# Routing tables built column by column, the router's last turns in other banks, and rounds and loads in another order

## What was changed

The tables are built by one `tensor_scalar` for each of 32 columns (`row_entry`: compare with the tile, then multiply with the row number; `in_slot`: compare with the slot), instead of by whole-table operations with broadcast operands; `iota_p` becomes f16. The tile mask `in_tile` is still needed for the table of probabilities and is made later. The last batch's router turns go to the four banks `pX` instead of two banks `pB` by turns, and numbers and places of the filler matmuls are changed. `second_weight_max` is cut in chunks and moved within the rounds. Splits of expert 0's weights move from round 0 to later places, GpSimd's `second_scale_c` also waits for `s_inv`, and loads of experts 2, 4 and 7 are reordered.

```diff
-        iota_p = small("iota_p", P)
+        iota_p = sb("iota_p", [P, P], F16)
+        def turn_bank(b, t):
+            return pB[t % 2] if b < B - 1 else pX[t]
 ...
@@ SyncE, loads @@
             def load_cT(b):
-                wait(sp, "ac_s", b)
+                wait(sp, "ac_s", KI * b)
 ...
             load_c(B - 1)
-            load_w(sp, 2)
+            load_w(sp, 2, (0,))
             load_residual(B - 1)
+            load_w(sp, 2, (1,))
 ...
-            load_w(sp, 4, (1, 0))
+            load_w(sp, 4, (1,))
             wait(sp, "xn2_s", T * B)
             sp.dma_start(xn2_rows[...], xn2).then_inc(s["xn2_out_s"], 16)
+            load_w(sp, 4, (0,))
             load_w(sp, 5, (1,))
+            load_w(sp, 7)
@@ GpSimd, second_scale_c @@
                 wait(g, "c_in_s", 16 * (b + 1))
+                if b + 1 < B:
+                    wait(g, "sinv_s", b + 2)
@@ VectorE @@
-            def second_weight_max(b):
+            def second_weight_chunk(b, k):
 ...
-                v.tensor_reduce(ac[:, :], cT_in, X, ALU.max, apply_absolute_value=True).then_inc(s["ac_s"], 1)
+                v.tensor_reduce(ac[:, k:k + 1], cT_in[:, k, :], X, ALU.max, apply_absolute_value=True).then_inc(s["ac_s"], 1)
+
+            def second_weight_ratio(b):
 ...
+            def second_weight_max(b):
+                for k in range(KI):
+                    second_weight_chunk(b, k)
+                second_weight_ratio(b)
@@ VectorE, rounds @@
                 if r == B:
-                    split_low_piece(0, 1)
+                    split_low_piece(0, 0)
 ...
                 second_out(r - 2, 1)
+                if r > 1:
+                    second_weight_chunk(r, 0)
                 second_out(r - 2, 2)
                 second_stats(r - 2, range(1))
                 second_out(r - 2, 3)
-                second_stats(r - 2, range(1, T))
+                second_stats(r - 2, range(1, T - 1))
+                if r > 1:
+                    second_weight_chunk(r, 1)
+                second_stats(r - 2, range(T - 1, T))
                 second_norm(r - 2)
+                if r > 1:
+                    second_weight_ratio(r)
 ...
                 first_gate(r - 1, 2)
+                if r == B:
+                    split_low_part(0, 1, 0)
 ...
                 first_out(r - 1, 3)
+                if r == B:
+                    split_low_part(0, 1, 1)
+                if r == 1:
+                    second_weight_max(1)
                 second_col_max(r - 1, 0)
 ...
                 if r == 0:
                     first_smooth(0)
-                    split_low_piece(0, 0)
-                else:
-                    second_weight_max(r)
                 second_shift(r - 2)
@@ VectorE, tables @@
-            step(v.tensor_tensor(in_tile, iota_tb, tile_b, ALU.is_equal))
-            v.tensor_tensor(row_entry, in_tile, row_b, ALU.mult)
+            for j in range(J):
+                v.tensor_scalar(row_entry[:, j, :], iota_t[:, :], tile_flat[:, j:j + 1], row_flat[:, j:j + 1],
+                                ALU.is_equal, ALU.mult)
             v.wait_ge(s["init_s"], 16)
-            for k in range(TOPK):
-                slot_b = slot_of[:, k, :].rearrange("p (j a) -> p j a", a=1).to_broadcast([P, NTOK, P])
-                v.tensor_tensor(in_slot[:, k * NTOK:(k + 1) * NTOK, :], iota_pb, slot_b, ALU.is_equal
-                                ).then_inc(s["table_free"], 1)
+            for j in range(J):
+                last = v.tensor_scalar(in_slot[:, j, :], iota_p[:, :], slot_flat[:, j:j + 1], None, ALU.is_equal)
+                if j % NTOK == NTOK - 1:
+                    last.then_inc(s["table_free"], 1)
 ...
             split_low_part(3, 1, 1)
+            step(v.tensor_tensor(in_tile, iota_tb, tile_b, ALU.is_equal))
             for n_v, src in enumerate((p_hi[:, :, :], prob_lo)):
@@ ScalarE @@
                 if r == 0:
-                    split_high_piece(0, 0)
                 first_scale_x(r, range(KD))
                 first_broadcast(r)
                 if r == 0:
-                    split_high_piece(0, 1)
+                    split_high(0)
 ...
             act.activation(ex, gap, ACT.Exp).then_inc(s["exp_s"], 1)
-            load_w(act, 7)
@@ TensorE, router_turn @@
-                if t < 2:
+                if b == B - 1:
+                    wait(pe, "a_s", T * B)
+                elif t < 2:
                     wait(pe, "y_s", T * b + T - t)
@@ TensorE, rounds @@
                 if r == B + 1:
-                    keep_clock(pA[0], 10)
+                    keep_clock(pA[0], 14)
                 second_turn_rows(r - 2)
+                if r == B + 1:
+                    keep_clock(pA[0], 3)
                 second_turn_weights(r - 2)
+                if r == B + 1:
+                    keep_clock(pA[0], 3)
 ...
                 if r == B + 1:
-                    keep_clock(pA[0], 4)
+                    keep_clock(pA[0], 9)
 ...
+                else:
+                    router_turn(r - 2, 0)
+                    keep_clock(pH[1], 3)
+                    router_turn(r - 2, 1)
+                    router_product(r - 2, 0)
+                    router_turn(r - 2, 2)
+                    router_product(r - 2, 1)
+                    router_turn(r - 2, 3)
+                    router_product(r - 2, 2)
+                    keep_clock(pA[0], 1)
+                    router_product(r - 2, 3)
 ...
@@ TensorE, tables @@
-            keep_clock(pA[0], 14)
+            keep_clock(pA[0], 10)
             pe.wait_ge(s["used_s"], 1)
 ...
-            keep_clock(pA[0], 28)
 ...
```

More of the change, by code:

```diff
@@ L126, in build_program @@
         ws_max, w_sc, w_rq = small("ws_max", T), small("w_sc", T), small("w_rq", T)
-        ac, ac_c, ac_r, aa = small("ac", KI), small("ac_c", KI), small("ac_r", KI), small("aa", KI)
+        ac, ac_c, ac_r, aa = small("ac", KI), small("ac_c", KI), small("ac_r", 2, KI), small("aa", KI)
         ratio2, s2_raw, s2_col, s2_inv = small("ratio2", KI), small("s2_raw", KI), small("s2_col", KI), small("s2_inv", KI)
@@ L649, in second_weight_max @@
                 wait(v, "cT_in_s", 16 * (b + 1))
-                v.tensor_reduce(ac[:, :], cT_in, X, ALU.max, apply_absolute_value=True).then_inc(s["ac_s"], 1)
-                wait(v, "ac_s", b + 1)
+                v.tensor_reduce(ac[:, k:k + 1], cT_in[:, k, :], X, ALU.max, apply_absolute_value=True).then_inc(s["ac_s"], 1)
+            def second_weight_ratio(b):
+                if b not in range(B):
+                    return
+                wait(v, "ac_s", KI * (b + 1))
                 v.tensor_scalar(ac_c[:, :], ac[:, :], EPS, None, ALU.max).then_inc(s["acc_s"], 1)
                 wait(v, "acc_s", b + 1)
-                v.reciprocal(ac_r[:, :], ac_c[:, :]).then_inc(s["acr_s"], 1)
+                v.reciprocal(ac_r[:, b % 2, :], ac_c[:, :]).then_inc(s["acr_s"], 1)
+            def second_weight_max(b):
+                for k in range(KI):
+                    second_weight_chunk(b, k)
+                second_weight_ratio(b)
             def second_col_max(b, k):
@@ L670, in second_ratio @@
                 wait(v, "acr_s", b + 1)
-                v.scalar_tensor_tensor(out=ratio2[:, :], in0=aa_w[:, :], scalar=EPS, in1=ac_r[:, :],
+                v.scalar_tensor_tensor(out=ratio2[:, :], in0=aa_w[:, :], scalar=EPS, in1=ac_r[:, b % 2, :],
                                        op0=ALU.max, op1=ALU.mult).then_inc(s["ratio2_s"], 1)
@@ L877, in _ @@
             iota_tb = iota_t[:, :].rearrange("p (a t) -> p a t", a=1).to_broadcast([P, J, NT])
-            step(v.tensor_tensor(in_tile, iota_tb, tile_b, ALU.is_equal))
-            row_b = row_no.rearrange("p k i -> p (k i)").rearrange("p (j a) -> p j a", a=1).to_broadcast([P, J, NT])
-            v.tensor_tensor(row_entry, in_tile, row_b, ALU.mult)
-            iota_pb = iota_p[:, :].rearrange("p (a m) -> p a m", a=1).to_broadcast([P, NTOK, P])
+            tile_flat, slot_flat, row_flat = (m.rearrange("p k i -> p (k i)") for m in (tile_of, slot_of, row_no))
+            for j in range(J):
+                v.tensor_scalar(row_entry[:, j, :], iota_t[:, :], tile_flat[:, j:j + 1], row_flat[:, j:j + 1],
+                                ALU.is_equal, ALU.mult)
             v.wait_ge(s["init_s"], 16)
-            for k in range(TOPK):
-                slot_b = slot_of[:, k, :].rearrange("p (j a) -> p j a", a=1).to_broadcast([P, NTOK, P])
-                v.tensor_tensor(in_slot[:, k * NTOK:(k + 1) * NTOK, :], iota_pb, slot_b, ALU.is_equal
-                                ).then_inc(s["table_free"], 1)
+            for j in range(J):
+                last = v.tensor_scalar(in_slot[:, j, :], iota_p[:, :], slot_flat[:, j:j + 1], None, ALU.is_equal)
+                if j % NTOK == NTOK - 1:
+                    last.then_inc(s["table_free"], 1)
             ends_b = n_ends[:, :].rearrange("p (a e) -> p a e", a=1).to_broadcast([P, NT, E])
@@ L1140, in second_rows @@
                 wait(act, "router", b)
```

(36 more changed lines are left out.)

## What the kernel has to compute

```python
x = x + tanh(g_xattn) * expert(layernorm(x), gate_up, down)   # one SmoothQuant int8 pair of products for each batch
x = x + tanh(g_ffn) * moe(layernorm(x), Wg, W1, W2, W3)       # 8 experts, each token goes to 2 of them

def smooth_quant_linear(x, w):
    s = sqrt(max(amax_cols(x), EPS) / max(amax_cols(w), EPS))
    xs, ws = x / s, w * s
    x_scale, w_scale = amax_rows(xs) / 127, amax_rows(ws) / 127
    return round(xs / x_scale) @ round(ws / w_scale).T * x_scale * w_scale.T

def moe(x):
    top, index = top_k(x @ Wg.T, 2);  probs = softmax(top)
    return sum over e of w[e] * (silu(x @ W1[e].T) * (x @ W2[e].T)) @ W3[e].T
```

## The kernel as it stood

| What | us |
|---|---|
| Median of 3 runs (460.94 to 461.29) | 460.94 |
| The profiled execution's own time | 456.32 |
| Its span | 454.6 |
| Router's last products and turns on TensorE | 175.49 to 184.0 |
| Experts picked, tile and slot worked out, on VectorE | 184.0 to 192.9 |
| Tables on VectorE | 192.94 to 200.3 |
| First product of the expert loop on TensorE | about 207 |
| Second tile's first product | 213.0 |
| Loop over tiles | to the end |

### One profiled run, no edit

How to read it: one execution, slowest core, us unless ns; L and a number is a source line. 1 busy time by engine, 2 the same in 40 slices (tenths; PEclk the granted TensorE clock), 3 DMA queues, 4 the chain that set the end, 5 groups by cost and what they waited for, 6 DMA issues and landing times.

```text
span 454.6 us, 8719 instructions
## 1 busy us (share of the span) xinstructions
PE 401.2 (88%) x2571; PEld 253.3 (56%) x2572; DVE 270.2 (59%) x551; ACT 245.9 (54%) x419; POOL 187.7 (41%) x200
## 2 busy tenths in 40 slices
PE   7689778979868977968999999999999999999991
PEld 2375555755745746525555556666666666665650
DVE  4687999998898685798977233333333333333220
ACT  1485595796788872655475344444444444444430
POOL 2040553346355134015466444444444444444222
PEclk9969999899899896769999999999999999999998
DMA  7866538495067276793686978878778878778633
GB/s 277 349 265 248 184 136 275 161 406 175 15 207 299 83 252 277 243 345 112 94 140 114 135 122 138 135 130 140 135 136 137 138 138 137 129 131 132 94 48 46
DMA packets 58539, 77.96 MB, mean 171 GB/s; under 512 B 41553, under 2 KB 41553, under 8 KB 54545
## 3 DMA queue, kind: packets, MB, share of 16 engines
q1 hardware_dynamic: 45792, 47.60, 36.3%
q0 software_dynamic: 8736, 20.45, 26.3%
q10 hardware_dynamic: 3984, 9.57, 5.6%
HBM read 49.04 MB, written 18.87 MB: 149 GB/s over the span
## 4 chain that ended last, share of the span: by engine, by line
PE 50%; DVE 18%; DMA 11%; ACT 9%; issue 5%; POOL 4%; SPq 1%; POOLq 1%; ACTq 0%; DVEq 0%
PE pH L1538 25%; PE pY L1562 13%; DMA rows<-x_in,turn_ix 5%; POOL w_hi L456 3%; DMA w_stage<-wexp 3%; PE pB L1549 2%; PE pY L1421 2%; PE pB L1429 2%; ACT w_hi L1003 2%; DMA xn<-xn_rows,turn_ix 2%; DVE ax L583 2%; ACT xn L1017 1%; DVE xs_max L607 1%; ACT w_hi L1033 1%; DVE x_st L551 1%
## 5 line engine op out<-in xcount | busy, mean ns | idle before, releaser
L1538 PE MATMUL pH<-w_hi,a 128*128 x416 | 101.6, 313 | 1.8 <-DVE a L912 1.8
L1562 PE MATMUL pY<-w_hi,first_space 128*128 x234 | 76.0, 379 | 2.6 <-ACT first_space L1223 1.6
L1538 PE MATMUL pH<-w_lo,a 128*128 x208 | 65.0, 313 | 0.0
L492 POOL DMA_INDIRECT rows<-x_in,turn_ix x33 | 54.9, 1663 | 16.8 <-issue 16.8
L924 DVE COPY first_space<-pB 128x384 f16<-128x384 f16 x39 | 13.9, 357 | 76.9 <-PE pB L1549 76.9
L1538 PEld LDWEIGHTS pH<-w_hi,a 128*128 128x128 f16 x416 | 40.7, 98 | 24.0 <-issue 2.7
L1538 PE MATMUL pH<-w_hi,xn 128*128 x208 | 50.8, 313 | 0.0
L941 DVE SCALAR_TENSOR_TENSOR first_space<-pH,first_space 128x352 f32<-128x352 f32 x39 | 20.4, 524 | 48.1 <-PE pH L1538 46.8
L1230 ACT ACTIVATE x_in<-pY,y_tmp 128x512 f32<-128x512 f32 x39 | 26.8, 686 | 34.0 <-PE pY L1562 32.8
L1562 PE MATMUL pY<-w_lo,first_space 128*128 x117 | 44.3, 379 | 0.0
L1218 ACT ACTIVATE first_space<-first_space 128x352 f16<-128x352 f32 x39 | 19.3, 495 | 45.3 <-DVE first_space L941 45.3
(11 more groups left out here) (226 smaller groups left out, 831.5 us busy)
## 6 DMA issues: line engine op xcount, KB each, us to landing
w_stage<-wexp SPq DMA_DIRECT2D x8, 1088.0 KB, 10.1
w_lo<-wexp SPq DMA_DIRECT2D x5, 1088.0 KB, 7.2
w_hi<-w_turned SPq DMA_DIRECT2D x4, 1024.0 KB, 7.1
w_hi<-w_t SPq DMA_DIRECT2D x4, 1024.0 KB, 5.9
w_hi<-x_t SPq DMA_DIRECT2D x4, 1024.0 KB, 6.4
rows<-w_hi ACTq DMA_DIRECT2D x4, 1024.0 KB, 6.3
x_in<-x_t SPq DMA_DIRECT2D x3, 1024.0 KB, 7.3
xn_rows<-w_lo ACTq DMA_DIRECT2D x3, 1024.0 KB, 8.4
```

Of the source, the lines that this page charges most:

```text
L492: g.indirect_dma_start(out=rows, out_offset=bass.IndirectOffsetOnAxis(ap=ids, axis=0), in_=y_out[:, j, :], in_offset=None, compute_op=ALU. ...
L1538: last = pe.matmul(pH[part][:, 0:H], xT[j][:, half + k, :], weights(ws, e, lo, lo + H), start=(k == 0 and m == 0), stop=(k == KD - 1 and m ...
L1562: last = pe.matmul(pY[0][:, :], hs[:, k, :], weights(ws, e, lo, lo + D), start=(k == 0 and m == 0), stop=(k == KH - 1 and m == 2))
```

## Forecast, written ahead of the run

Three stretches of the chain of waits carry the change, ahead of an expert loop of unchanged TensorE work. 3.5 + 1.5 + 4 - 1 - 2.4 = 5.6 us gained gives 455.3 us, between 450 and 460.5 us.

## Timing with the edit

The edit cost 1.1% of the run time.

The changed kernel is slower. Its time is 1.0107 times that of the kernel before, 95% interval 1.0063 to 1.0151; medians of 8 runs each are 465.04 and 460.94 us. The prediction was 455.3 us. A ratio compares the kernels' fast executions alone, those within 1.5% of the fastest, so it is not quite the quotient of the medians, and of the traces only that of experiment 3 is of a slow one.

What follows compares the result with a forecast made beforehand.

Steps and rivals of the forecast that it cites:

- The tables: Table building on VectorE as 64 small operations, 8.3 us instead of 7.4, plus the 1.46 us later mask: 2.4 us lost.
- round 0: ScalarE waits there for the first expert's weights before scaling activations; the split moves behind them: 1.5 us gained.
- The rounds: Rounds ahead of the router's last products: 1.5 us and 4 us gained, 1 us given back.
- three middle rounds: VectorE's column maximum moves to partly waiting places and GpSimd starts later: about 1.3 us each, 4 us gained.
- 1 us given back: Split pieces of expert weights that move into the fifth round cost 1 us.
- The router: Last router turns and products, 8.5 us at half clock, take about 4.3 us if the clock holds: 3.5 us gained.
- The expert loop: TensorE work behind the three stretches, left alone; what is gained or lost ahead of it should reach the end.
- The strongest way to the other side: Small operations at 0.24 us each (9.4 us more with the mask) and a low router clock: about 466 us.

Runs made afterwards that it cites:

- experiment 3: The changed kernel with the 28 filler matmuls after the prefix sums put back; 466.66 us, 1.014 times the kernel before.

## Review

### Why the prediction was wrong

**The tables (the first step that failed, and the main cause of the slower time).** I forecast 2.4 us lost, from 0.11 us for each of the 32 row operations and 0.15 us for each of the 32 slot operations. They take 0.212 and 0.165 us: the two tables went from 7.4 to 12.0 us, and the tile mask, now made after them, adds 1.45 us to VectorE's path. From the scores to the second tile's first product were 29.0 us before and are 34.8 us after, 5.8 us more; the 0.3 us that 4.6 and 1.45 us would be above that were won back where VectorE waits for ScalarE (0.29 instead of 0.65 us). This is the main cause of the slower time. It is shown both ways: with the old tables put back in the changed kernel the ratio to before fell from 1.0107 to 0.9977 (0.9931 to 1.0024) and the stretch to 29.3 us; with the new tables alone in the old kernel the ratio was 1.0107 (1.0007 to 1.0208) and the stretch 34.8 us.

**Why the operations were mis-sized.** The one row that I had, with one pointer scalar (an operand with one value for each partition), showed 0.24 us with its latency, and I took most of that for latency; the new row operation has two such scalars. Measured alone in rows of 32, a 39-column operation takes 0.091 us with no pointer scalar, 0.152 with one and 0.212 with two; 128 columns of f16 take 0.105, 0.165 and 0.226 us. So the 64 operations cost 32 x 0.091 + 32 x 0.105 = 6.3 us without their pointer scalars, and the 96 pointer scalars another 96 x 0.06 = 5.8 us: 12.1 us, where 12.0 were measured. The broadcast form before cost 1.46 us for 1,248 elements (1.17 ns each) and 4.49 us for 4,096 (1.10 ns each). That is 2 x 0.046 = 0.09 us for the two passes over one set of 39 tiles, against 0.212 now, and 0.14 us for a set of 128 slots, against 0.165. A column by itself is cheaper in the new form: with one pointer scalar 39 columns of f32 take 0.152 us and 128 take 0.199, which is 0.53 ns a column, half of the broadcast form's price. What loses is what each operation pays whatever its width, here 0.07 us and 0.06 more for each pointer scalar. The Trainium skill, "VectorE: DVE Perf Modes", section "The TRN2 errata — SBUF-src ops pay a fixed extra latency per instruction", has the rule that many small tiles pay a latency each that one large tile pays once, and 58 cycles at 0.96 GHz as its price; from it and the 0.53 ns a column an operation of 39 columns is estimated at 60 + 39 x 0.53 = 81 ns. The trace, 91 ns without a pointer scalar, agrees about; with two pointer scalars the measurement, 212 ns, is over twice that, and the measurement decides.

**The rounds (the second step that failed, and the largest term).** I forecast 1.5 us from round 0, 4 us from three middle rounds, and 1 us given back, each counted as if what left the chain shortened it. None of the 4.5 us reached the router's last products, which start at 175.50 us against 175.49, and in three kernels with the same rounds at 176.63 to 178.91. Round 0 did gain 1.95 us. In the middle rounds VectorE was ready earlier, as forecast: around 50 us it had the factors for the scaling (`s_inv`) 2.45 us earlier, around 85 us 2.25 us. But other engines then set the time. Around 50 us VectorE waited 1.16 us for GpSimd's scaling of `c`, which the change makes wait for `s_inv`, and only 1.18 us of lead were left. Around 85 us ScalarE's scaling waited for a broadcast on TensorE that stands behind the router's products (a wait of 2.41 us), with norm outputs and a store behind it, and 0.11 us were left. That broadcast started at 85.99 us, 1.3 us later than before, since the 24 transposes ahead of it took 4.4 us instead of 2.7, at a granted clock of 0.81 from 76 to 85 us instead of 0.99, and three fillers now stand between the products. With the broadcast put ahead of the products, the scaling started 2.2 us earlier, and VectorE's row maxima 0.55 us earlier in that round and 0.8 us in the next: again they waited for GpSimd. So one wait handed the round to the next. How much of it is TensorE's clock stays open. With the old number of fillers put back the clock was lower still (0.62), the fourth batch stood where it was (130.28 against 130.12 us), and the time rose to 1.0273 times before (1.0178 to 1.0368), so the fewer fillers aren't shown to be what lowered it.

**The router.** I forecast a stretch of about 4.3 us had the clock held, and counted 3.5 us gained. The stretch went from 8.53 to 6.28 us, 2.25 us gained: half of its products ran at the full 2.4 GHz (granted clock 1.00) and half at 1.2 GHz (0.51). The direction was right and the size too large. In other kernels with the same order of the router it took up to 8.47 us, so this gain isn't had in every execution.

**The expert loop.** That what is lost ahead of it reaches the end was right: the second tile's first product came 3.53 us later and the span was 3.8 us longer. The 28 filler matmuls, without which TensorE stood idle for 13 us before the table product, were not the cause: put back, they gave no gain (1.014 times before, 1.0056 to 1.0225), and the 18 fillers behind the tables took 5.15 us either way. In two other kernels without the 28 those 18 took 6.26 and 6.73 us, so that leaving them out can cost about 1 us in some executions isn't ruled out.

**The sum.** By the two traces it is 0.0 (rounds) - 2.24 (router) + 5.77 (tables and mask) + 0.27 (behind it) = 3.8 us, the difference of the spans. The forecast was 5.6 us the other way; of the 9.4 us between, 4.5 are the rounds, 3.4 the tables, 1.3 the router and 0.3 what lies behind. With the tables as forecast and the rounds as measured the time would have been about the same as before, and with the rounds as forecast and the tables as measured about 0.7 us would have been gained, so either step alone took nearly all of the 5.6 us. The chance of 0.85 for a faster time leaned on rounds that I had not followed past the first wait. The strongest way to the other side that I named, small operations at their full price of 0.24 us and a clock that stays low at the router, gave 466 us, near the 465.04 measured, but that is luck: the operations took 0.212 and 0.165 us, the router gained 2.25 us, and the 4.5 us that it still counted for the rounds did not come.

**Left open.** What makes the router run at the full clock in one execution and not in another wasn't settled: in four kernels with the same order of work up to there it took 6.26, 6.28, 6.28 and 7.64 us. GpSimd's new wait and the other moves in the loads weren't tried alone; with the tables put back, all that is left of the change measures no difference from before.

### What to carry to other kernels

Before one wide VectorE operation is cut into one for each column, multiply the count by the price of a short operation with its pointer scalars, here 0.09 to 0.105 us and 0.06 us for each scalar; the broadcast operand at 1.1 to 1.2 ns an element was cheaper at 39 elements a column and still at 128. An estimate from 0.152 us at 39 columns, 0.199 us at 128 and 1.1 ns an element puts the break-even of one f32 operation with one pointer scalar at about 230 columns; no run tried it. When work leaves a chain, look up what each engine behind it waits for next, before counting it as gained; here TensorE's broadcast and GpSimd's scaling stood behind the wait that was taken away. An estimate for a short operation needs a row of the same form run back to back, and where none is in the trace, the range should hold its standing price.

### What the runs showed of the hardware

- Each `[128, 1]` f32 pointer scalar cost VectorE 0.06 us in an instruction, at both widths measured (39 columns of f32: 0.091, 0.152, 0.212 us with none, one and two; 128 columns of f16: 0.105, 0.165, 0.226 us). I had expected it to be nearly free behind another operation.
- From f32 to f16, 128 columns with one pointer scalar took 0.199 us, from f16 to f16 0.165 us: 0.034 us for the type of the input. From 39 to 128 columns of f32 (0.152 to 0.199 us) a column cost 0.53 ns, where the broadcast `tensor_tensor` cost 1.10 to 1.17 ns an element.
- TensorE's granted clock from 186 to 203 us was 0.57 in the changed kernel with 1.7 us of matmuls, and 0.80 with the 28 fillers put back. The same 18 fillers behind took 5.15 us in both.
- In the kernel before, GpSimd scaled `c` from 85.9 to 88.7 us, and four of VectorE's six small operations beside it took 0.65, 0.59, 0.35 and 0.74 us. Three of these four stand at this place in the changed kernel too, there ahead of GpSimd's scaling (from 86.99 us), and took 0.19, 0.19 and 0.16 us.
